# FFN up projections over 128 and twice 64 rows instead of twice 96, with GELU counted by chunk

## The diff under test

The 192 features are held as 128 and 64, and the 64 twice: in partitions 0 to 63 and again in 64 to 127. An up projection runs six matmuls of 128 rows, then for chunks m and m + 3 one matmul of 64 rows each, in rows 0 to 63 and rows 64 to 127 of the array. The weights are laid out to match. The turn writes the 64 features twice, by two matmuls against the identity in two column halves. The dense layer's six chunks lie in six PSUM banks and are counted by pairs; an expert's up is counted once as a whole. GELU is counted by chunk, and `down` waits for each chunk in the order in which GELU runs: 0, 3, 1, 4, 2, 5. The four `keep_busy` matmuls between up(0) and down(0) are gone.

```diff
-        w_up = sb("w_up", [HALF, LAYERS_UP, 2, HIDDEN])
+        w_up = sb("w_up", [128, LAYERS_UP, HIDDEN + HIDDEN // 2])
-        w_gate = sb("w_gate", [HALF, 2, EXPERTS])
+        w_gate = sb("w_gate", [128, 2, EXPERTS])
-        fT = sb("fT", [HALF, 2, 2, TILE])
+        fT = sb("fT", [128, 2, 2, TILE])
...
-        def up_bank(n):
-            return ps[:, n % 4, 0:UP_UNIT * TILE]
-        UP_UNITS = HCH // UP_UNIT
+        UP_BANKS = (((0, 1), (2, 3), (5, 7)), (2, 3), (0, 1))
+        def up_place(e, side, m):
+            if e == 0:
+                return banks[:, UP_BANKS[0][m][side], 0:TILE]
+            return banks[:, UP_BANKS[1 + (e - 1) % 2][side], TILE * m:TILE * (m + 1)]
+        HIDDEN_ORDER = [(side, m) for m in range(UP_UNIT) for side in range(2)]
...
-                    nc.tensor.transpose(dk[0:HALF, 0, 0:TILE], src[:, 0:HALF], ident)
-                    nc.tensor.transpose(yb[0:HALF, 1, 0:TILE], src[:, HALF:WIDTH], ident).then_inc(m_turned, 1)
+                    nc.tensor.transpose(dk[:, 0, 0:TILE], src[:, 0:128], ident)
+                    for side in range(2):
+                        mm = nc.tensor.matmul(yb[64 * side:64 * (side + 1), 1, 0:TILE], src[:, 128:WIDTH], ident,
+                                              start=True, stop=True, tile_position=(0, 64 * side),
+                                              skip_group_check=True)
+                    mm.then_inc(m_turned, 1)
...
                 def up(e):
                     i = min(e, 1)
-                    for unit in range(UP_UNITS):
-                        n = e * UP_UNITS + unit
-                        if unit == 0 and e <= 1:
-                            pe.wait_ge(mT_done, 2 * (e + 1))
-                        if n >= 4:
-                            pe.wait_ge(gelu_done, n - 3)
+                    if e <= 1:
+                        pe.wait_ge(mT_done, 2 * (e + 1))
+                    else:
+                        pe.wait_ge(gelu_done, HCH * (e - 1))
+                    for side in range(2):
                         for m in range(UP_UNIT):
-                            chunk = UP_UNIT * unit + m
-                            hidden = slice(128 * chunk, 128 * (chunk + 1))
-                            out = up_bank(n)[:, TILE * m:TILE * (m + 1)]
-                            mm = halves(out, lambda c: w_up[:, e, c, hidden], lambda c: fT[:, i, c, :])
-                        mm.then_inc(up_done, 1)
+                            chunk = UP_UNIT * side + m
+                            nc.tensor.matmul(up_place(e, side, m), w_up[:, e, 128 * chunk:128 * (chunk + 1)],
+                                             fT[:, i, 0, :], start=(e == 0 or m == 0), stop=False,
+                                             skip_group_check=True)
+                    for m in range(UP_UNIT):
+                        for side in range(2):
+                            rows = slice(64 * side, 64 * (side + 1))
+                            mm = nc.tensor.matmul(up_place(e, side, m),
+                                                  w_up[rows, e, HIDDEN + 128 * m:HIDDEN + 128 * (m + 1)],
+                                                  fT[rows, i, 1, :], start=False, stop=True,
+                                                  tile_position=(64 * side, 0), skip_group_check=True)
+                        if e == 0 or m == UP_UNIT - 1:
+                            mm.then_inc(up_done, 1)
 
                 def down(e):
                     if e >= 3:
                         pe.wait_ge(dn_used, e - 2)
-                    for m in range(HCH):
-                        if m % UP_UNIT == 0:
-                            pe.wait_ge(gelu_done, UP_UNITS * e + m // UP_UNIT + 1)
-                        mm = nc.tensor.matmul(yb[:, e % 2, 0:WIDTH], act[e % 2][:, m, :], w_dn[:, e, m, :],
-                                              start=(m == 0), stop=(m == HCH - 1))
+                    for n, (side, m) in enumerate(HIDDEN_ORDER):
+                        pe.wait_ge(gelu_done, HCH * e + n + 1)
+                        chunk = UP_UNIT * side + m
+                        mm = nc.tensor.matmul(yb[:, e % 2, 0:WIDTH], act[e % 2][:, chunk, :], w_dn[:, e, chunk, :],
+                                              start=(n == 0), stop=(n == HCH - 1))
                     mm.then_inc(dn_done, 1)
...
                 up(0)
-                keep_busy(4)
                 down(0)
                 keep_busy(42)
...
-                halves(dk[:, 1, 0:EXPERTS], lambda c: fT[:, 1, c, :], lambda c: w_gate[:, c, :]).then_inc(lg_done, 1)
+                nc.tensor.matmul(dk[:, 1, 0:EXPERTS], fT[:, 1, 0, :], w_gate[:, 0, :], start=True, stop=False)
+                nc.tensor.matmul(dk[:, 1, 0:EXPERTS], fT[0:64, 1, 1, :], w_gate[0:64, 1, :], start=False,
+                                 stop=True).then_inc(lg_done, 1)
...
                 def gelu(e):
-                    for unit in range(UP_UNITS):
-                        n = e * UP_UNITS + unit
-                        sc.wait_ge(up_done, n + 1)
-                        if e >= 2:
-                            sc.wait_ge(dn_done, e - 1)
-                        for m in range(UP_UNIT):
-                            chunk = UP_UNIT * unit + m
-                            ins = nc.scalar.activation(act[e % 2][:, chunk, :], up_bank(n)[:, TILE * m:TILE * (m + 1)],
-                                                       ACT.Gelu, bias=b_up[:, e, chunk:chunk + 1])
-                        ins.then_inc(gelu_done, 1)
+                    if e >= 1:
+                        sc.wait_ge(up_done, UP_UNIT + e)
+                    if e >= 2:
+                        sc.wait_ge(dn_done, e - 1)
+                    for side, m in HIDDEN_ORDER:
+                        if e == 0 and side == 0:
+                            sc.wait_ge(up_done, m + 1)
+                        chunk = UP_UNIT * side + m
+                        nc.scalar.activation(act[e % 2][:, chunk, :], up_place(e, side, m), ACT.Gelu,
+                                             bias=b_up[:, e, chunk:chunk + 1]).then_inc(gelu_done, 1)
```

More of the change, by code:

```diff
@@ L436, in _ @@
                             ("w_qkv1", w_qkv[1][:, :, :], t["w_qkv1"]), ("w_o1", w_o[1][:, :, :], t["w_o1"]),
-                            ("w_up", w_up[:, :, :, :], t["w_up"]), ("w_dn", w_dn[:, :, :, :], t["w_dn"]),
+                            ("w_up", w_up[:, :, :], t["w_up"]), ("w_dn", w_dn[:, :, :, :], t["w_dn"]),
                             ("b_ex", b_ex[:, :], t["b_ex"]), ("w_gate", w_gate[:, :, :], t["w_gate"])):
@@ L1191, in ffn_turn @@
                     dve.wait_ge(m_turned, i + 1)
-                    nc.vector.tensor_copy(fT[:, i, 0, :], dk[0:HALF, 0, 0:TILE]).then_inc(mT_done, 1)
+                    nc.vector.tensor_copy(fT[:, i, 0, :], dk[:, 0, 0:TILE]).then_inc(mT_done, 1)
                 ffn_turn(0)
@@ L1403, in gelu @@
                 def gelu(e):
-                    for unit in range(UP_UNITS):
-                        n = e * UP_UNITS + unit
-                        sc.wait_ge(up_done, n + 1)
-                        if e >= 2:
-                            sc.wait_ge(dn_done, e - 1)
-                        for m in range(UP_UNIT):
-                            chunk = UP_UNIT * unit + m
-                            ins = nc.scalar.activation(act[e % 2][:, chunk, :], up_bank(n)[:, TILE * m:TILE * (m + 1)],
-                                                       ACT.Gelu, bias=b_up[:, e, chunk:chunk + 1])
-                        ins.then_inc(gelu_done, 1)
+                    if e >= 1:
[8 more added lines that the diff above has]
+                                             bias=b_up[:, e, chunk:chunk + 1]).then_inc(gelu_done, 1)
                 def ffn_turn(i):
                     sc.wait_ge(m_turned, i + 1)
-                    nc.scalar.activation(fT[:, i, 1, :], yb[0:HALF, 1, 0:TILE], ACT.Copy).then_inc(mT_done, 1)
+                    nc.scalar.activation(fT[:, i, 1, :], yb[:, 1, 0:TILE], ACT.Copy).then_inc(mT_done, 1)
                 ffn_turn(0)
@@ L1532 @@
     "w_qkv1": (HALF, 2, 2 * QUADS * 128 + WIDTH),
-    "w_o0": (128, QUADS, WIDTH), "w_o1": (128, QUADS, WIDTH), "w_up": (HALF, LAYERS_UP, 2, HIDDEN), "w_dn": (128, LAYERS_UP, HCH, WIDTH), "b_ex": (EXPERTS, WIDTH),
-    "w_gate": (HALF, 2, EXPERTS),
+    "w_o0": (128, QUADS, WIDTH), "w_o1": (128, QUADS, WIDTH), "w_up": (128, LAYERS_UP, HIDDEN + HIDDEN // 2), "w_dn": (128, LAYERS_UP, HCH, WIDTH), "b_ex": (EXPERTS, WIDTH),
+    "w_gate": (128, 2, EXPERTS),
 }
@@ L1598 @@
     b_up = np.concatenate([i["L1_ffn_mlp_b1"][None], i["L1_ffn_exp_b1"]]).reshape(LAYERS_UP, HCH, 128)
+    w_gate = zeros(128, 2, EXPERTS)
+    w_gate[:, 0], w_gate[0:WIDTH - 128, 1] = i["L1_ffn_gate_w"].T[0:128], i["L1_ffn_gate_w"].T[128:]
     shared = {
@@ L1611 @@
                 i["L1_ffn_out_b"], i["L1_ffn_ln2_g"], i["L1_ffn_ln2_b"], i["L1_ffn_mlp_b2"], i["L1_ffn_gate_b"]]),
-        "w_up": up.reshape(LAYERS_UP, 2, HALF, HIDDEN).transpose(2, 0, 1, 3),
```

(4 more changed lines are left out.)

## The program it belongs to

```python
h = _ln(x, ln1_g, ln1_b)
...                                   # attention over 12 heads of 16
x = x + ctx @ out_w.T + out_b
x = x + gelu(x @ mlp_w1 + mlp_b1) @ mlp_w2 + mlp_b2      # dense FFN, 192 -> 768 -> 192
xm = _ln(x, ln2_g, ln2_b)
logits = xm @ gate_w.T + gate_b
topv, topi = top_k(logits, 2)                            # 2 of 4 experts
gates = softmax(topv)
...
for e in range(4):                                       # every expert on every token
    he = gelu(xm @ exp_w1[e] + exp_b1[e])
    oe = he @ exp_w2[e] + exp_b2[e]
    moe_out = moe_out + comb[..., e:e + 1] * oe
return x + moe_out
```

## Where the time went without the edit

| | |
|---|---|
| median of 3 runs | 158.89 us (158.72 to 159.13) |
| the profiled execution | 158.98 us, span 157.2 us on its slowest core |
| spans of the 8 cores | 155.9 to 157.2 us |
| TensorE matmul / weight load busy | 141.9 us (90%) / 121.4 us (77%) |
| VectorE, ScalarE, GpSimd busy | 92.4, 60.7, 51.7 us |
| granted TensorE clock, 124 to 152 us | 1.00 |
| up matmuls (L454, `fT`,`w_up`), 120 records | 14.5 us busy, mean 277 ns |
| down matmuls (L873), 60 records | 10.7 us busy, mean 326 to 330 ns |
| GELU (L1411), 30 | 8.7 us busy, mean 366 to 367 ns |

### Its profile

One profiled execution on the slowest core, in us unless ns is written; L12 is line 12 of the kernel. 1 busy time (PEld: TensorE's weight loads), 2 busy tenths in 40 slices (PEclk: granted clock), 3 DMA queues, 4 the chain that ended last, 5 costly groups with the idle time before them and its releaser, 6 DMA issues.

```text
span 157.2 us, 3651 instructions; the slowest of 8 cores (155.9 to 157.2 us)
## 1 busy us (share of the span) xinstructions
PE 141.9 (90%) x1548; PEld 121.4 (77%) x1548; DVE 92.4 (59%) x202; ACT 60.7 (39%) x138; POOL 51.7 (33%) x55
## 2 busy tenths in 40 slices
PE   7899999798877887899999998899899898999993
PEld 7878689676655665788778877897777798999992
DVE  3548699999999999845245426871743505041111
ACT  3039667663355546001233343014247140362240
POOL 0340906677776677810600020059102103000000
PEclk9999999999999999999999999999999999999999
DMA  6899998999800000000000000000000000000000
GB/s 117 195 239 255 242 298 188 235 211 328 361 5 0 0 0 4 0 4 0 2 4 0 4 0 4 0 2 0 4 0 4 0 0 4 0 0 4 0 0 25
DMA packets 1986, 10.77 MB, mean 69 GB/s; under 512 B 353, under 2 KB 838, under 8 KB 1746
## 3 DMA queue, kind: packets, MB, share of 16 engines
q1 hardware_dynamic: 1970, 10.54, 26.1%
HBM read 10.45 MB, written 0.10 MB: 67 GB/s over the span
## 4 chain that ended last, share of the span: by engine, by line
PE 44%; DVE 7%; issue 5%; ACT 1%; POOL 1%; POOLq 0%; DVEq 0%
PE banks L454 15%; PE banks L686 7%; PE banks L449 6%; PE banks L873 5%; PE banks L724 2%; PE banks L629 2%; PE banks L716 2%; DVE states L1059 1%; PE banks L648 1%; DVE sp_three L1146 1%; PE banks L707 1%; DVE y_s L1143 1%; DVE y_s L1141 1%; PE banks L601 1%; PE banks L656 1%
## 5 line engine op out<-in xcount | busy, mean ns | idle before, releaser
L449 PE MATMUL banks<-warm 128*128 128x128 bf16 x438 | 31.3, 233 | 1.3 <-DVE warm L926 1.0
L449 PEld LDWEIGHTS banks<-warm 128*128 128x128 bf16 x438 | 28.8, 106 | 3.4 <-issue 1.0
L1479 POOL TENSOR_TENSOR states<-states,C_rows 128x1024 f32<-128x1024 f32 x11 | 26.2, 2383 | 11.7 <-DVE states L1059 10.2
L1059 DVE TENSOR_TENSOR_SCAN states<-sp_three,banks 128x512 f32<-128x512 f32 x24 | 27.9, 1203 | 0.3 <-ACT sp_three L1330 0.3
L532 PEld LDWEIGHTS banks<-parts,slot_store 128*128 128x128 f32 x192 | 23.8, 190 | 5.4 <-issue 5.3
L532 PE MATMUL banks<-parts,slot_store 128*128 128x256 f32 x192 | 26.4, 289 | 1.1 <-ACT sp_three L1330 0.8
L1330 ACT ACTIVATE sp_three<-banks,a_neg 128x255 f32<-128x255 f32 x48 | 18.8, 474 | 17.0 <-PE banks L532 17.0
L1124 DVE TENSOR_REDUCE slot_store<-banks 128x2 fp32r<-128x512 f32 (+1 forms) x18 | 9.7, 596 | 9.8 <-PE banks L686 9.8
L1052 DVE TENSOR_TENSOR banks<-banks,B_rows 128x512 f32<-128x512 f32 x24 | 15.3, 687 | 0.0
L454 PE MATMUL banks<-fT,w_up 96*128 96x128 f32 x120 | 14.5, 277 | 0.0
L454 PEld LDWEIGHTS banks<-fT,w_up 96*128 96x128 f32 x120 | 13.8, 192 | 0.3
(11 more groups left out here) (199 smaller groups left out, 195.3 us busy)
## 6 DMA issues: line engine op xcount, KB each, us to landing
w_up<-w_up_dram SPq DMA_DIRECT2D x1, 2880.0 KB, 29.8
w_dn<-w_dn_dram SPq DMA_DIRECT2D x1, 2880.0 KB, 35.8
w_qkv<-w_qkv_dram SPq DMA_DIRECT2D x2, 720.0 KB, 15.3
rows_of<-rows_of_dram SPq DMA_DIRECT2D x1, 770.0 KB, 11.3
w_o<-w_o_dram SPq DMA_DIRECT2D x2, 288.0 KB, 15.6
consts<-consts_dram SPq DMA_DIRECT2D x1, 474.0 KB, 7.3
second<-second_dram SPq DMA_DIRECT2D x1, 459.0 KB, 5.9
xT<-xT_dram SPq DMA_DIRECT2D x1, 192.0 KB, 2.9
```

The source lines that it names most:

```text
L449: nc.tensor.matmul(where, warm[:, :], warm[:, :], start=True, stop=True, skip_group_check=True)
L1059: nc.vector.tensor_tensor_scan(state[g % HELD][:, order], decays[g % 2][:, order], now[:, order], 0.0, ALU.mult, ALU.add).then_inc(scan_do ...
L1479: nc.gpsimd.tensor_tensor(now[:, :], now[:, :], C_rows[:, :], ALU.mult).then_inc(cmul_done, 1)
```

## Expected

The prediction took TensorE to bound the kernel from the second turn on. Its terms, 2.2 (ups) + 0.7 (early down(0)) - 0.2 (turns) = 2.7 us, took 158.89 to 156.2 us, range 155.3 to 157.3.

## Measured

New time over old: 0.9943, so faster.

The changed kernel is faster by 0.6%: the ratio of its time to the time before is 0.9943, 95% interval 0.9921 to 0.9965, which is 0.9 us of 158.9 us. (The plain median of its 12 runs, 158.32 us, holds four runs in which one core had a lower clock; the ratio leaves such runs out on both sides.) The forecast was 156.2 us, 2.7 us saved, with a range of 155.3 to 157.3 us.

What follows compares the result with a forecast made beforehand.

Steps and rivals of the forecast that it cites:

- That TensorE is the chain from the second turn on, and that what it sheds there is time: Second turn to end: waits almost only on TensorE, GELU and VectorE hidden beside it; each later up 2.68 us.
- That the two 64-row matmuls of a pair overlap: In each up: two halves on different rows come to 0.11 to 0.15 us a matmul, 0.7 to 0.9 us for six.
- That an up would take 2.05 to 2.2 us: Expert ups: 2.05 to 2.2 us instead of 2.68, about 0.55 us saved, four times, 2.2 us.
- the price of the packed matmuls: From attention's score matmuls, four side by side: 24 records in 0.88 us, 0.073 us a matmul against 0.22 unshared.
- The turn: Each turn's second transpose becomes two matmuls of two records each: about 0.1 us later, twice.
- The dense layer: Dense up(0) to GELU to down(0): first chunk ready after its own pair, down(0) starts about 0.7 us earlier.
- The strongest slow case of the forecast: Halves run in turn at 0.22 us each, 20 added waits cost some 0.05 us each: 159.4 us; slower 0.04.

## Looking back

### Why the direction was right and the size wrong

**Main cause of the outcome.** Three parts of the change add up to the 1.02 us that the tail gained (29.79 to 28.77 us); the tail is the time from the first transpose of the feed-forward part to the last VectorE operation. The first two parts were measured by undoing them, the third is what was left. The packing of the 64-row matmuls in pairs gives 1.30 us: with it alone undone (full matmuls with zero rows) the tail was 30.07 us. The new turn, with its two column-half matmuls, costs 0.53 us: with it undone as well, 29.54 us. The remaining 0.25 us lies in the dense layer (with packing and turn undone, 2.78 us from up(0) to down(0) in place of 3.01), in the count by chunk and the four missing warm matmuls, which no run tells apart. Packing would give far more, 0.67 us in each of five ups, if going between 128-row and 64-row matmuls (a passage, in what follows) were free; it costs 0.20 us each time, in and out, ten times in the ups alone.

**That TensorE is the chain from the second turn on, and that what it sheds there is time: right.** The chain stayed on TensorE. GELU of an expert, which now waits for a whole up, never held anything: with the packing and the turn undone, and the new counting kept, the stretch from up(1) to the end was 20.17 us, as before.

**That the two 64-row matmuls of a pair overlap: right, and more than forecast.** Both loads of a pair start together, and the next two records follow 0.112 us later, so the six record pairs of an up need 0.67 us; the forecast had 0.7 to 0.9. The Trainium skill states in "TensorE: Matmul & The Clock Gate", Part 3, that matmuls on different row groups run at the same time and start about 4 ns apart; here too they run at the same time, and start 7 ns apart.

**That an up would take 2.05 to 2.2 us: this step failed.** It takes 2.40 us from load to load. The forecast added the time of six 128-row matmuls and of six packed ones and put nothing between the two groups. The term left out is the passage: the load behind the last matmul of one kind starts 0.31 to 0.32 us after the one ahead, where 0.11 is the pace. So 1.34 + 0.67 + 2 x 0.20 = 2.41 us, 0.27 us saved and not 0.55. The four experts' ups were to give 2.2 us; the stretch from up(1) to the end, which holds them, gave 1.13 us (20.17 to 19.04). That it belongs to the passage, and neither to 64-row matmuls nor to waits, was shown both ways: the same matmuls with four passages fewer around the gate logits had a tail 0.68 us shorter (157.1 us in all), with 16 more a tail 3.15 us longer (161.05 us), 0.197 us a passage. Up(3) saved 0.48 us from load to load (2.88 to 2.40), since the gate-bias matmul of four rows behind it had cost a passage already. The Trainium skill says in "TensorEngine Tiling (Array Packing)", Tiling Modes, Key Properties, that a change of tiling mode drains TensorE. The trace agrees in that each change from 128 rows to 64 and back has a price here, 0.20 us; whether TensorE drains in that time, no run here shows.

**How the price of the packed matmuls was misread.** The forecast took it from the attention's score matmuls, 24 records on four row groups in 0.88 us, divided by 12 matmuls, and called that threefold overlap. The number holds a passage: four at a time make 6 steps of 0.112 us, 0.67 us, and the other 0.20 us is half of the passage in and half of the passage out. The changed kernel's 12 records in pairs also are 6 steps, and also take 0.87 us. A fixed cost was read as a rate; and its part that falls outside the group, on the matmuls ahead (1.43 us from the first of the twelve to the pairs in place of 1.34) and behind (down(1) 2.05 us in place of 1.95), was not looked for.

**The gate logits: not in the forecast.** Split into 128 and 64 rows as well, they gained two passages, which cost 0.10 us each where they stand behind matmuls of four columns; with the end of the passage from up(1)'s pairs it is 0.63 us in place of 0.36 from their first matmul to up(2).

**The turn: right in kind, size off.** Forecast 0.1 us each time for two records more, measured 0.29 and 0.28. The two matmuls in column halves also bring a passage in: the first of them starts 0.23 us after the first transpose, where a plain second transpose starts 0.12 to 0.14 us after it, and the copies of the tokens start 0.72 us after it in place of 0.43. The passage out stands beside these copies and adds nothing.

**The dense layer: mostly right.** down(0) was to start 0.7 us earlier behind up(0) and starts 0.52 us earlier, as the passage stands ahead of the first pair and so of the first GELU.

The strongest slow case of the forecast had two legs: halves that run one after the other, and 20 added waits at 0.05 us. Neither is there: the halves start 7 ns apart, and with packing and turn undone but all added waits kept, the stretch from up(1) to the end took the 20.17 us of the kernel before.

### What to carry to other kernels

Price a packing of small f32 matmuls of 128 columns as its steps plus two passages of 0.2 us for each group (the price of this kernel, at a granted clock of 1.00), not as a rate taken from another packed group. Put matmuls of the same tile size next to each other across the borders of tensors and layers, small helper matmuls included (here worth 0.68 us in one place). Three matmuls of 0.22 us saved are a gain of 0.67 us that two passages reduce to 0.27.

### What was not expected of the hardware

- Going between 128 and 64 rows costs 0.20 us each way. The group of 32-row score matmuls holds the same 0.20 us over its pace, and the load behind the turn's column halves starts 0.20 us later than behind a plain transpose (0.31 us behind the last one, in place of 0.11). Going between 96 and 128 rows costs nothing (0.11 us from load to load, the plain pace).
- Behind matmuls of four columns the same passage costs 0.10 us. Part of the price is there without a passage: with the packing undone, the twelve matmul records behind the gate logits take 1.44 us on the chain, where those of a later up take 1.34.
- Two 64-row f32 matmuls of 128 columns in different row halves take the time of one: records 7 ns apart, the next pair 0.112 us later. What the passage does in that time was not separated further: the rows show only when the next load starts.
